# Second product in four pieces between the sections of the block products, and the W1 sums on VectorE

### Which function is being tuned?

```python
h = jnp.einsum('bsd,bdh->bsh', x, W[itok]) + b[itok][:, None, :]      # 4 x 1024 x 512
probs = softmax(h.reshape(t, d) @ Wr);  eidx = argmax(probs)          # 8 experts
# dispatch: the first 512 tokens of each expert, in order; p_tok their probability
hid = jnp.maximum(jnp.einsum('ecd,edf->ecf', xe, W1), 0.0)            # first product, f = 2048
ye  = jnp.einsum('ecf,efd->ecd', hid, W2)                             # second product
y   = zeros.at[dispatch].add(ye * p_tok * valid)
out = x + y
```

### What was edited?

TensorE's step becomes four sections of block products (first and fifth, second and sixth, seventh and third, fourth), each followed by a quarter (12 matmuls) of the second product of the quarter before. The order of matmuls within a block product and the number of matmuls stay the same. From the fourth quarter on (`sum_w1` for quarters 3 to 31, counted from 0), the four W1 sums of a quarter are made by VectorE at the start of its step. The W2 splits of ScalarE and VectorE move to the start of the step, the splits of W1 and of the tokens are spread between the hidden tiles, and `finish` is called for one token block at a time.

```diff
-                pool.wait_ge(s_y, SB * e + s + 2)
+                pool.wait_ge(s_y, SB * (e + 1) + s + 1)
...
-                    g = QN * e + q
-                    if 2 <= g < E * QN - 1:
-                        sum_w1(g + 1)
...
             def relus_and_w1(i, u, more):
+                new = more and u == QN - 1
 
                 if more:
                     act.wait_ge(s_prod, event(i, u, P2B))
                 relu(i, u, 0)
                 act.wait_ge(s_prod, event(i, u, P3B))
                 relu(i, u, 1)
+                if new:
+                    split_x(i, 0)
+                    split_x(i, 1)
+                elif more and u > 1:
+                    split_w1(i, u, 2)
                 act.wait_ge(s_prod, event(i, u, P4A))
                 relu(i, u, 2)
                 act.wait_ge(s_prod, event(i, u, P4B))
                 relu(i, u, 3)
+                if new or u == 1:
+                    split_w1(i, u, 2)
                 if more:
-                    split_w1(i, u, 2)
                     split_w1(i, u, 3)
+                if new:
+                    split_x(i, 2)
+                    split_x(i, 3)
...
             def step(i, u, last=False):
                 copies(i, u)
-                relus_and_w1(i, u, not last)
-                if u == QN - 1 and not last:
-                    for grp in range(len(GROUPS)):
-                        split_x(i, grp)
                 for half in range(2):
                     split_w2(i, u, half)
+                relus_and_w1(i, u, not last)
...
+            def take_scale(i):
+                dve.wait_ge(s_y, steps(i, 0, 1) + SB)
                 nc.vector.tensor_copy(p_cur[:, :], p_all[:, bass.ds(i, 1), :].rearrange("p o s -> p (o s)")
                                       ).then_inc(s_pcur, 1)
                 dve.wait_ge(s_pcur, i + 1)
                 dve.wait_ge(s_xg, i * 64 + 64)
-                for s in range(SB):
-                    dve.wait_ge(s_f2, steps(i, 0, 1) + s + 1)
-                    nc.vector.scalar_tensor_tensor(rows[:, 1, s, :], y_ps[:, s, :], p_cur[:, s:s + 1],
-                                                   rows[:, 1, s, :], ALU.mult, ALU.add).then_inc(s_y, 1)
-
-            def adds(i, u, last=False):
+
+            def finish(i, s):
+                dve.wait_ge(s_f2, steps(i, 0, 1) + s + 1)
+                nc.vector.scalar_tensor_tensor(rows[:, 1, s, :], y_ps[:, s, :], p_cur[:, s:s + 1],
+                                               rows[:, 1, s, :], ALU.mult, ALU.add).then_inc(s_y, 1)
+
+            def add_fifths(i, u):
                 dve.wait_ge(s_copied, steps(i, u, 4) + 2)
                 dve.wait_ge(s_prod, event(i, u, P6A))
                 add_fifth(u, 0)
                 dve.wait_ge(s_copied, steps(i, u, 4) + 4)
                 dve.wait_ge(s_prod, event(i, u, P2B))
                 add_fifth(u, 1)
+
...
+            def sum_w1(i, u):
+
+                slot = (u + 1) % 2
+                dve.wait_ge(s_stage[slot], steps(i, 0, 8) + 16 * (A_LOADS[slot] + (u + 1) // 2 + 1))
+                nc.vector.tensor_tensor(w1_sum(0), w1_raw(1, 0, slot), w1_raw(1, 1, slot), ALU.add).then_inc(s_comb, 1)
+                nc.vector.tensor_tensor(w1_sum(2), w1_raw(0, 0, slot), w1_raw(1, 0, slot), ALU.subtract
+                                        ).then_inc(s_comb, 1)
+                dve.wait_ge(s_comb, steps(i, u + 1, 4) + 1)
+                nc.vector.tensor_tensor(w1_sum(1), w1_sum(0), w1_raw(0, 0, slot), ALU.subtract).then_inc(s_comb, 1)
+                dve.wait_ge(s_comb, steps(i, u + 1, 4) + 3)
+                nc.vector.tensor_tensor(w1_sum(3), w1_raw(0, 1, slot), w1_sum(1), ALU.subtract).then_inc(s_comb, 1)
+
+            def step(i, u, last=False):
+                new, done = u == QN - 1 and not last, u == QN
+                if not last:
+                    dve.wait_ge(s_w1lo, steps(i, u, len(GROUPS)) + 3)
+                    sum_w1(i, u)
+                for half in range(2):
+                    split_w2(i, u, half)
+                add_fifths(i, u)
+                if done:
+                    take_scale(i)
+                    finish(i, 0)
+                if not last:
+                    split_w1(i, u, 0)
+                    split_w1(i, u, 1)
                 dve.wait_ge(s_prod, event(i, u, P7A))
                 end_fourth(u, 0)
-                if u == 1:
-                    split_w2(0, 0, 0)
-                elif not last:
-                    split_w1(i, u, 0)
+                hidden_lo(i, u, 0)
                 dve.wait_ge(s_prod, event(i, u, P7B))
                 end_fourth(u, 1)
-                if u == 1:
-                    split_w2(0, 0, 1)
-                    split_w1(i, u, 0)
-
-            def rest_of_step(i, u, last=False):
-                for tile in range(QF):
-                    hidden_lo(i, u, tile)
+                if done:
+                    finish(i, 1)
+                hidden_lo(i, u, 1)
+                if new:
+                    split_x(i, 0)
+                    split_x(i, 1)
+                elif not last:
+                    split_w1(i, u, 2)
+                if done:
+                    finish(i, 2)
+                hidden_lo(i, u, 2)
+                hidden_lo(i, u, 3)
+                if new:
+                    split_w1(i, u, 2)
                 if not last:
-                    for grp in range(1, len(GROUPS)):
-                        split_w1(i, u, grp)
-                    if u == QN - 1:
-                        for grp in range(len(GROUPS)):
-                            split_x(i, grp)
-                for half in range(2):
-                    split_w2(i, u, half)
+                    split_w1(i, u, 3)
+                if new:
+                    split_x(i, 2)
+                    split_x(i, 3)
+                if done:
+                    finish(i, 3)
...
+            def first_and_fifth(i, u):
...
+            def second_and_sixth(i, u):
...
+            def seventh_and_third(i, u):
                 pe.wait_ge(s_w1lo, steps(i, u, len(GROUPS)) + 3)
-                x_split(2)
+                wait_x(i, u, 2)
                 pe.wait_ge(s_add, steps(i, u, 4) + 1)
                 multiply(P7, lower(u)[0][:, LEFT], 0).then_inc(s_prod, 1)
...
+            def fourth(i, u):
...
-            def second_product(i, q):
-                pe.wait_ge(s_w2lo, steps(i, q + 1, 2))
-                if q == 0:
-                    pe.wait_ge(s_y, steps(i, 0, 1) + 1)
-                pe.wait_ge(s_accf, steps(i, q + 1, QF) + NT)
-                for s in range(SB):
-                    for jj in range(QF):
-                        for a, w in PARTS:
-                            last = nc.tensor.matmul(y_ps[:, s, :], hts[:, (q % 2) * QF + jj, a, s * P:(s + 1) * P],
-                                                    w2s[:, q % 2, w, jj, :],
-                                                    start=(q == 0 and jj == 0 and (a, w) == (HI, HI)),
-                                                    stop=(q == QN - 1 and jj == QF - 1 and (a, w) == (LO, HI)))
-                    if q == QN - 1:
-                        last.then_inc(s_f2, 1)
+            def second_product(i, q, s):
+
+                first, last_q = q % QN == 0, q % QN == QN - 1
+                if first:
+                    pe.wait_ge(s_y, steps(i, q, 1) + s + 1)
+                if s == 0:
+                    pe.wait_ge(s_w2lo, steps(i, q + 1, 2))
+                    pe.wait_ge(s_accf, steps(i, q + 1, QF) + NT)
+                for jj in range(QF):
+                    for a, w in PARTS:
+                        last = nc.tensor.matmul(y_ps[:, s, :], hts[:, (q % 2) * QF + jj, a, s * P:(s + 1) * P],
+                                                w2s[:, q % 2, w, jj, :],
+                                                start=(first and jj == 0 and (a, w) == (HI, HI)),
+                                                stop=(last_q and jj == QF - 1 and (a, w) == (LO, HI)))
+                if last_q:
+                    last.then_inc(s_f2, 1)
+
+            def step(i, u):
+                first_and_fifth(i, u)
+                second_product(i, u - 1, 0)
+                second_and_sixth(i, u)
+                second_product(i, u - 1, 1)
+                seventh_and_third(i, u)
+                second_product(i, u - 1, 2)
+                fourth(i, u)
+                second_product(i, u - 1, 3)
 
             first_quarter()
+            first_and_fifth(0, 1)
+            second_and_sixth(0, 1)
+            seventh_and_third(0, 1)
+            fourth(0, 1)
+            for s in range(SB):
+                second_product(0, 0, s)
             with pe.Fori(0, E - 1) as i:
-                for u in range(1, QN + 1):
-                    first_product(i, u)
-                    second_product(i, u - 1)
-            for u in range(1, QN):
-                first_product(E - 1, u)
-                second_product(E - 1, u - 1)
-            second_product(E - 1, QN - 1)
```

(6 more changed lines are left out.)

### What did one profiled run look like?

One profiled execution on the slowest core, in us unless ns is written; L12 is line 12 of the kernel. 1 busy time (PEld: TensorE's weight loads), 2 busy tenths in 40 slices (PEclk: granted clock), 3 DMA queues, 4 the chain that ended last, 5 costly groups with the idle time before them and its releaser, 6 DMA issues.

```text
span 804.8 us, 14176 instructions
## 1 busy us (share of the span) xinstructions
PE 792.1 (98%) x5255; PEld 703.4 (87%) x5255; DVE 567.0 (70%) x764; ACT 350.8 (44%) x541; POOL 501.5 (62%) x396
## 2 busy tenths in 40 slices
PE   8999998999999999999999999999999999999997
PEld 6788877899999999999999999999999999999996
DVE  5677898777855796479647964796588757786531
ACT  4322336446444544445444544454446444644420
POOL 1000147888587867788687868786868687816601
PEclk9999999999999999999999999999999999999999
DMA  8987643652544254535453354417441744242301
GB/s 278 356 301 279 229 124 131 195 153 100 189 160 151 87 171 168 169 104 179 159 163 117 118 215 149 143 58 268 143 156 52 251 144 126 101 163 93 123 1 53
DMA packets 61103, 127.20 MB, mean 158 GB/s; under 512 B 8310, under 2 KB 8310, under 8 KB 60562
## 3 DMA queue, kind: packets, MB, share of 16 engines
q1 hardware_dynamic: 47714, 95.19, 34.4%
q0 software_dynamic: 13216, 31.38, 11.8%
q10 hardware_dynamic: 144, 0.26, 0.1%
HBM read 110.13 MB, written 25.17 MB: 168 GB/s over the span
## 4 chain that ended last, share of the span: by engine, by line
PE 82%; DVE 2%; DMA 1%; ACT 0%; POOL 0%; issue 0%; POOLq 0%
PE y_ps L1474 43%; PE acc_ps L1378 20%; PE tp_ps L1378 19%; DMA early_rows<-h_rows,tok_all 1%; DVE x_split L1037 1%; DVE w_split L949 0%; DVE w_split L943 0%; DVE first_x_sums L1041 0%; ACT x_split L710 0%; POOL early_rows L520 0%; POOL out L550 0%; DVE acc_ps L1048 0%; DVE rows L1076 0%; PE y_ps L1354 0%; ACT turned L750 0%
## 5 line engine op out<-in xcount | busy, mean ns | idle before, releaser
L1474 PE MATMUL y_ps<-w_split,xt_split 128*128 128x512 f32 x1536 | 354.1, 390 | 1.1 <-DVE w_split L949 1.1
L1474 PEld LDWEIGHTS y_ps<-w_split,xt_split 128*128 128x128 f32 x1536 | 286.4, 188 | 59.4 <-issue 1.3
L1378 PE MATMUL tp_ps<-x_split,w_split 128*128 128x256 f32 x1344 | 185.4, 283 | 1.9 <-DVE x_split L1037 0.9
L1378 PE MATMUL acc_ps<-x_split,w_split 128*128 128x256 f32 x1344 | 185.1, 283 | 0.6 <-ACT acc_ps L756 0.3
L1378 PEld LDWEIGHTS tp_ps<-x_split,w_split 128*128 128x128 f32 x1344 | 172.6, 192 | 4.0 <-DVE x_split L1037 1.3
L1378 PEld LDWEIGHTS acc_ps<-x_split,w_split 128*128 128x128 f32 x1344 | 172.5, 192 | 2.5 <-issue 0.9
L534 POOL DMA_INDIRECT rows<-h_rows,idx_all x112 | 133.6, 1193 | 40.1 <-issue 29.7
L949 DVE TENSOR_TENSOR w_split<-stage,w_split 128x1024 fp32r<-128x1024 f32 x64 | 94.4, 1513 | 0.3 <-ACT w_split L659 0.3
L550 POOL DMA_INDIRECT out<-rows,put_all x32 | 31.9, 996 | 92.5 <-DVE rows L1076 86.9
L652 ACT ACTIVATE w_split<-stage 128x1024 fp32r<-128x1024 f32 x64 | 53.8, 840 | 67.2 <-PE acc_ps L1378 33.3
L491 POOL TENSOR_TENSOR w_sums<-stage 128x512 f32<-128x512 f32 x32 | 46.5, 1452 | 48.2 <-DVE w_split L943 33.4
(11 more groups left out here) (177 smaller groups left out, 867.5 us busy)
## 6 DMA issues: line engine op xcount, KB each, us to landing
stage<-w SPq DMA_DIRECT2D x64, 1024.0 KB, 5.2
b_rows<-x SPq DMA_DIRECT2D x8, 1024.0 KB
h_rows<-rows POOLq DMA_DIRECT2D x6, 1024.0 KB, 9.8
stage<-cond_wt SPq DMA_DIRECT2D x4, 1024.0 KB
x_more<-x_t SPq DMA_DIRECT2D x4, 1024.0 KB, 10.2
stage<-x_t SPq DMA_DIRECT2D x3, 1024.0 KB, 7.1
stage<-cond_w SPq DMA_DIRECT2D x3, 1024.0 KB, 9.8
h_rows<-rows SPq DMA_DIRECT2D x8, 256.0 KB, 2.1
```

The lines of the kernel that those rows point to most:

```text
L1378: last = nc.tensor.matmul(out, w1s[wg][:, w, wb, k, f], xes[xg][:, a, xb, k, :], start=start and k == 0 and (w, a) == (HI, HI), stop=True, ...
L1474: last = nc.tensor.matmul(y_ps[:, s, :], hts[:, (q % 2) * QF + jj, a, s * P:(s + 1) * P], w2s[:, q % 2, w, jj, :], start=(q == 0 and jj == ...
```

### How long did it take before?

| what | value |
|---|---|
| time, median of 3 runs (lowest to highest) | 806.47 us (805.55 to 806.64) |
| the profiled execution: its time, its span | 806.58 us, 804.8 us |
| TensorE busy | 792.1 us, 98% of the span |
| VectorE busy | 567.0 us, 70% |
| GpSimd busy | 501.5 us, 62% |
| ScalarE busy | 350.8 us, 44% |
| granted TensorE clock, mean | 0.999 |
| 1536 matmuls of the second product (128x512), each | 390 ns |
| 1344 + 1344 matmuls of the block products (128x256), each | 283 ns |
| 32 GpSimd sums of W1 at line 496, each | 1767 ns |
| 16 VectorE additions of the fifth product at line 1044, each | 432 ns |

### What happened to the run time?

The edit cost 1.7% of the run time.

The changed kernel takes 819.93 us (median of 8 runs, 819.28 to 820.92) against 806.1 us for the kernel before, timed beside it (8 runs, 805.46 to 806.68): a ratio of 1.0172, 95% interval 1.0161 to 1.0183. It is 13.8 us slower. The mean granted TensorE clock is 0.999 in the profiled execution of each.

A forecast was written before the change was run, and what follows sets the result against it. TensorE alone was taken to set the pace past the opening, so the change could only add waits: seven stalls of 1.9 us, 13 us in all, on 806.4 us, giving 819.5 us, range 807.5 to 826.

The forecast's parts named there:

- Outside the opening TensorE alone sets the pace, and reordering its matmuls gains nothing.: Past the opening: the next step begins 20.98 us after the last with no gap; reordering the same matmuls removes nothing.
- Most steps have reserve enough for four more operations on VectorE.: In most steps: VectorE gains four operations of about 0.6 us each; over 1 us reserve at each handover, no wait.
- In seven steps the sums meet GpSimd's, and the slowed row of work ends behind the time at which TensorE wants the add.: Step before a new expert: VectorE's 4.7 us become about 9.2; first add ends near 13.1 us, wanted at 11.2 us.
- The stall is 1.9 us, 13 us in all.: TensorE before the seventh product, in the step before each new expert: about 1.9 us, seven times, 13 us.
- TensorE has the same cost per matmul before and after a change of stream.: Between second-product and block-product matmuls on TensorE: no gap and unchanged cost per matmul, so no added time.
- The way to the other side: VectorE's sums served ahead of GpSimd's or under 0.6 us each: adds before 11.2 us, time 806.4 us; within 0.2%: 0.18.

### Why was the prediction right, and the term it left out?

The main cause of the 13.8 us: seven times, in the step before a new expert, TensorE stands for VectorE's add of the fifth product, because the W1 sums that moved to VectorE run just when GpSimd makes its sums of the tokens, and each engine slows the other. These steps take 22.80 us in place of 21.04, 12.3 us in all. Three separate edits each took the stall away: holding GpSimd's sums back gave 807.13 us, moving the add ahead of the W2 splits 807.29, and giving the W1 sums back to GpSimd 807.23, beside 805.65 for the kernel before.

- *Outside the opening TensorE alone sets the pace, and reordering its matmuls gains nothing.* Right for the kernel before: TensorE was busy for 21.00 us of each 21.00 us stretch looked at, and no step became shorter.
- *Most steps have reserve enough for four more operations on VectorE.* Right: in an ordinary step of the changed kernel the four sums take 0.69 us each (0.6 was assumed) and the first add ends 7.7 us into the step, against 11.2 wanted.
- *In seven steps the sums meet GpSimd's, and the slowed row of work ends behind the time at which TensorE wants the add.* Right, in place and in mechanism. VectorE's four sums and two splits were put at 9.2 us and took 9.1 us (in the step that begins at 265.18 us, from 268.50 to 277.62); the first add was put at 13.1 us into the step and ended at 12.8. Three sums and one split were slowed, by 1.0 to 1.1 us each. GpSimd's sums, which the prediction let grow from 1.29 to 2.15 us, took 1.62 to 1.75. The Trainium skill, page "SBUF — State Buffer", section "Who interferes with whom", says that a VectorE instruction with two inputs in SBUF contends with a GpSimd instruction that reads SBUF. The trace agrees: 0.69 us alone, 1.66 to 1.79 us beside GpSimd, while a correction add on VectorE, with one of its inputs in PSUM, still took 0.42 us in the middle of a GpSimd sum (with GpSimd's sums held back, at 277.19 us, beside a sum from 276.15 to 278.42).
- *The stall is 1.9 us, 13 us in all.* The size was a little high: 1.76 us and 12.3 us.
- *TensorE has the same cost per matmul before and after a change of stream.* This step missed, by a small term. It was read from a step with two changes between the long and the short matmuls; with eight, 12 long matmuls take 2.75 us in place of 2.73 and the step 21.04 in place of 20.98. Over 30 steps that is 1.8 us, and the three kernels without the stall are 1.5 to 1.6 us above the kernel before (807.13 to 807.29 against 805.65).
- *Sum.* 13 us were predicted (7 x 1.9 is 13.3) and 13.8 measured; a term 0.7 to 1.0 us too large and one of 1.8 us left out partly cancelled. That the total is closer than its parts is luck.

The way to the other side, in which VectorE's sums keep their speed beside GpSimd's, didn't come about. The run that kept GpSimd away from them took 807.13 us, so even then the time would have been about 807 us and not the 806.4 us of that forecast.

### What carries over to other kernels?

When work moves to an engine with idle time, look at the one step in which that engine is already full, not at its mean: VectorE was 70% busy before, and the loss came from the step in which its transposes, its new sums and GpSimd's sums stood close together. Lay the engine's program order against the moment at which the pacing engine wants each result, and put that result first; here a swap of two calls was worth about 12 us (13.8 us above the kernel before with the old order, 1.6 us with the new). Where two engines slow each other, it can be enough to hold one's work back for a few microseconds, until the other has made the result that is wanted: here that brought 12 us too, and the two engines met later at no cost.

### What was not expected of the hardware?

Beside GpSimd, short VectorE operations grow by a larger factor than long ones, because both lose the same time. A 128x512 sum went from 0.69 to 1.79 us, 2.6 times as long; a 128x1024 split in the kernel before went from 1.17 to 2.27 us, 1.9 times. Both lost 1.1 us, somewhat less than one GpSimd sum takes alone (1.29 us).

The rows of the changed kernel's slow step show where that time goes: the two engines take turns. GpSimd's sums end at 270.30, 272.00 and 273.69 us, and VectorE's at 270.85, 272.55 and 274.24, each 0.55 us behind, about the 0.60 us from one VectorE sum to the next when they run alone. GpSimd's next sums end 1.14 to 1.17 us behind VectorE's. So each waits for the other's end and then does its own work. (The profile's spans on GpSimd are rough, but three sums in a row agree.) What an operation loses is then what was left of the other engine's when it began, and not a fixed price: with the W1 sums back on GpSimd, two splits of 1.17 us took 3.46 us together, because the first began at 268.24 us, just as a sum of GpSimd ended at 268.33, and only the second met a whole one. The Trainium skill, page "SBUF — State Buffer", section "SBUF: two separate sides", has it that whichever of two such instructions starts first holds the shared ports to its end and the other waits; these rows agree.

Changing between the two streams of matmuls costs TensorE time that a view of either stream alone doesn't show: 0.06 us for a step with eight changes in place of two, that is about 10 ns for each added one. All four kernels with the pieces have it, 21.04 us against 20.98 for a step without a wait; no run varied the number of pieces, so that the cost grows with the changes is an estimate from these two values.
